# The experts' weights loaded and split at the last turn of the loop, the first inputs loaded at once, and the clears spread over the split of the other weights

### What does this kernel compute?

```python
x = x + jnp.tanh(g_xattn[0]) * _L0_xattn_ref(_layernorm(x), ctx_1024, ctx_1024, mask_Bx1xSxS2_ik1)
x = x + jnp.tanh(g_ffn[0]) * _L0_ffn_ref(_layernorm(x), L0_ffn_Wg, ..., L0_ffn_b2)
x = x + jnp.tanh(g_xattn[1]) * _L1_xattn_ref(_layernorm(x), ctx_1024, mask_BxS2_ik0, L1_xattn_q_w, ...)
x = x + jnp.tanh(g_ffn[1]) * _L1_ffn_ref(_layernorm(x), ..., L1_ffn_ew1, L1_ffn_ew2)
# _L1_ffn_ref, the part whose weights the change moves (ew1: 8 x 256 x 256, ew2: 8 x 256 x 256)
h = jax.nn.gelu(jnp.einsum('nd,edh->neh', xf, ew1), approximate=False)
y = jnp.einsum('neh,ehd->ned', h, ew2)
routed_out = jnp.einsum('ned,ne->nd', y, comb)
```

### What does the change do?

The experts' weights leave the set-up. A callback runs on SyncE before the last turn (`groups`): it loads `ew1` as f32 into the key stacks and `ew2` into `prob`. After the turns ScalarE and VectorE split them in four quarters straight into the query stacks, where TensorE reads them; VectorE's share stands ahead of the tables. The DRAM tensor `experts_w` is gone. SyncE no longer waits for the clears ahead of the first turn; the waits stand at the first writes into the stacks. GpSimd clears the key stacks at once, the first query stack after the first chunk is split, and the second one, with its constant rows, after the first group's `inverse_std`.

```diff
@@ turns
             run_turn(groups - 1, l0=False, l1=True, pre=False, f1=True)
+            if last:
+                last()
             run_turn(groups, l0=False, l1=False, pre=False, f1=True)
@@ SyncE
-            for c, names in enumerate(CHUNKS + [("ew1",), ("ew2",)]):
-                if c >= 2:
-                    sp.wait_ge(w_high, c - 1)
-                    sp.wait_ge(w_low, c - 1)
+            for c, names in enumerate(CHUNKS):
...
-            for c in range(2):
-                sp.wait_ge(w_high, 3 + c)
-                sp.wait_ge(w_low, 3 + c)
-                for part in range(2):
-                    sp.dma_start(experts_w[part, :, c * EXPERTS:(c + 1) * EXPERTS], saved[2 * c + part])\
-                        .then_inc(experts_saved, 16)
...
+                    else:
+                        sp.wait_ge(base_stored.sem, base_stored.before(1))
                     sp.dma_start(x_ln[:, :, :], xg[i + 2]).then_inc(xl_loaded.sem, 16)
...
+                    else:
+                        sp.wait_ge(stacks_cleared, 3)
                     sp.wait_ge(lo["qa"].sem, lo["qa"].at(i + 2, KT - 1))
                     stack_queries(i + 2, 0)
...
-            sp.wait_ge(stacks_cleared, 3)
-            turns(run_turn, sp.Fori)
-            for part in range(2):
-                sp.dma_start(EW[part], experts_w[part]).then_inc(experts_loaded, 16)
+            def load_experts():
+                sp.wait_ge(st_ready[1].sem, st_ready[1].at(groups - 1, UNITS - 1))
+                for t in range(KT):
+                    sp.dma_start(experts_in[t], a["ew1"][t * P:(t + 1) * P, :]).then_inc(w_loaded[2], 16)
+                sp.wait_ge(av_done[1].sem, av_done[1].at(groups - 1, UNITS - 1))
+                rows_ = a["ew2"].rearrange("(c t p) n -> c p t n", c=2, p=P)
+                for c in range(2):
+                    sp.dma_start(experts_in[2 + c].rearrange("p (t n) -> p t n", n=D), rows_[c])\
+                        .then_inc(w_loaded[3], 16)
+
+            turns(run_turn, sp.Fori, load_experts)
@@ GpSimd
-            pool.wait_ge(w_low, 4)
-            for l in range(2):
-                pool.memset(QF[l][:, :], 0.0).then_inc(stacks_zeroed, 1)
-            pool.wait_ge(experts_saved, 4 * 16)
             for l in range(2):
                 pool.memset(KF[l][:, :], 0.0).then_inc(stacks_cleared, 1)
-            pool.wait_ge(stacks_zeroed, 2)
-            pool.wait_ge(stacks_cleared, 2)
-            pool.memset(QF[1][ROWS_AUG:ROWS_AUG + 8, :], KEY_OFF).then_inc(stacks_cleared, 1)
+
+            pool.wait_ge(w_low, 1)
+            pool.memset(QF[0][:, :], 0.0).then_inc(stacks_cleared, 1)
+
+            def clear_queries1():
+                pool.wait_ge(w_low, 2)
+                pool.memset(QF[1][:, :], 0.0).then_inc(stacks_cleared, 1)
+                pool.wait_ge(stacks_cleared, 4)
+                pool.memset(QF[1][ROWS_AUG:ROWS_AUG + 8, :], KEY_OFF).then_inc(stacks_cleared, 1)
+                pool.wait_ge(stacks_cleared, 5)
...
                         inverse_std(i + 2, "a")
+                        if not l0:
+                            clear_queries1()
@@ TensorE
-            pe.wait_ge(experts_loaded, 2 * 16)
+            pe.wait_ge(w_high, 6)
+            pe.wait_ge(w_low, 6)
@@ ScalarE
-            for c in range(2):
-                act.wait_ge(w_loaded[2 + c], 16)
-                act.activation(saved[2 * c], stage[c][:, :], ACT.Copy, scale=S_W).then_inc(w_high, 1)
             act.wait_ge(setup_done, 1)
-            act.wait_ge(experts_saved, 4 * 16)
...
             turns(run_turn, act.Fori)
+            for c in range(4):
+                act.wait_ge(w_loaded[2 + c // 2], 2 * 16)
+                act.activation(EW[0][:, c * (EXPERTS // 2):(c + 1) * (EXPERTS // 2)], experts_in[c], ACT.Copy, scale=S_W)\
+                    .then_inc(w_high, 1)
@@ VectorE
-            for c in range(2):
-                dve.wait_ge(w_high, 3 + c)
-                dve.scalar_tensor_tensor(out=saved[2 * c + 1], in0=stage[c][:, :], scalar=S_W, in1=saved[2 * c],
-                                         op0=ALU.mult, op1=ALU.subtract).then_inc(w_low, 1)
-            dve.wait_ge(w_low, 4)
+            dve.wait_ge(w_low, 2)
             dve.memset(idle[:, :], 0.0).then_inc(setup_done, 1)
...
             turns(run_turn, dve.Fori)
+            for c in range(4):
+                cols = slice(c * (EXPERTS // 2), (c + 1) * (EXPERTS // 2))
+                dve.wait_ge(w_high, 3 + c)
+                dve.scalar_tensor_tensor(out=EW[1][:, cols], in0=experts_in[c], scalar=S_W, in1=EW[0][:, cols],
+                                         op0=ALU.mult, op1=ALU.subtract).then_inc(w_low, 1)
```

More of the change, by code:

```diff
@@ L110, in build @@
     ydram = nc.dram_tensor("ydram", (tiles * TILE, D), F32, kind="Internal").ap()
-    experts_w = nc.dram_tensor("experts_w", (2, P, 2 * EXPERTS), F16, kind="Internal").ap()
     with ExitStack() as ctx:
@@ L136, in build @@
         PL = prob[:, 3072:4096].bitcast(F16).rearrange("p (b n) -> p b n", b=4)
-        saved = [KF[0], KF[1], prob[:, 0:2048].bitcast(F16), prob[:, 2048:4096].bitcast(F16)]
+        experts_in = [KF[0].bitcast(F32), KF[1].bitcast(F32), prob[:, 0:2048], prob[:, 2048:4096]]
         hid = sb("hid", [P, 4096], F32)
@@ L292, in build @@
         setup_done = sem("setup_done")
-        experts_saved = sem("experts_saved")
-        stacks_zeroed = sem("stacks_zeroed")
         stacks_cleared = sem("stacks_cleared")
@@ L366, in build @@
         spare_filled = sem("spare_filled")
-        experts_loaded = sem("experts_loaded")
         r_loaded = [signal(f"rows_loaded{p_}", range(2), 16) for p_ in range(2)]
@@ L407, in build, with turns @@
         block = ctx.enter_context(nc.Block())
-        def turns(run_turn, loop):
+        def turns(run_turn, loop, last=None):
             run_turn(-2, l0=False, l1=False, pre=True, f1=False)
@@ L443, in _ @@
                 sp.dma_start(dst, src).then_inc(small_loaded, 16)
-            for c, names in enumerate(CHUNKS + [("ew1",), ("ew2",)]):
-                if c >= 2:
-                    sp.wait_ge(w_high, c - 1)
-                    sp.wait_ge(w_low, c - 1)
+            for c, names in enumerate(CHUNKS):
                 at = 0
                 for name in names:
-                    n = W_COLS[name][1] if name in W_COLS else EXPERTS
+                    n = W_COLS[name][1]
                     k = a[name].shape[0] // P
@@ L503, in run_turn @@
                         sp.wait_ge(st_ready[1].sem, st_ready[1].at(i - 1, UNITS - 1))
+                    else:
+                        sp.wait_ge(stacks_cleared, 5)
                     sp.wait_ge(lo["k"].sem, lo["k"].at(i, KT - 1))
```

### Where does the old version spend its time?

How to read it: one execution, slowest core, us unless ns; L and a number is a source line. 1 busy time by engine, 2 the same in 40 slices (tenths; PEclk the granted TensorE clock), 3 DMA queues, 4 the chain that set the end, 5 groups by cost and what they waited for, 6 DMA issues and landing times. The chain is left out here.

```text
span 4422.6 us, 116490 instructions
## 1 busy us (share of the span) xinstructions
PE 3498.2 (79%) x40080; PEld 2573.5 (58%) x40081; DVE 2871.9 (65%) x8100; ACT 2399.8 (54%) x4287; POOL 2656.4 (60%) x3097
## 2 busy tenths in 40 slices
PE   0898888888899988898898988889888759998000
PEld 0566666666666666666666666666666547776000
DVE  2577677777777776777777777767776555555333
ACT  1566666666666666666666666666666425554000
POOL 3466666666665666666666666666656455554776
PEclk9999999999999999999999999999999879999555
DMA  4333333333333333333333333333331144444666
GB/s 144 92 92 94 95 86 93 94 87 86 86 86 91 93 86 86 86 86 92 94 88 87 92 95 87 95 97 86 91 86 45 44 165 147 146 146 143 202 202 189
DMA packets 291134, 462.13 MB, mean 104 GB/s; under 512 B 39974, under 2 KB 164668, under 8 KB 289596
## 3 DMA queue, kind: packets, MB, share of 16 engines
q1 hardware_dynamic: 252220, 350.18, 28.5%
q0 software_dynamic: 38400, 104.91, 8.2%
HBM read 257.82 MB, written 178.26 MB: 99 GB/s over the span
## 5 line engine op out<-in xcount | busy, mean ns | idle before, releaser
L640 POOL TENSOR_TENSOR prob<-prob 128x512 f16<-128x512 f32 x1024 | 1206.8, 1188 | 185.0 <-ACT prob L1151 182.4
L1409 DVE TENSOR_REDUCE negmax<-ps 128x4 bf16<-128x512 f32 x1024 | 700.4, 684 | 617.8 <-PE ps L780 613.5
L1149 ACT ACTIVATE prob<-ps,lnP 128x512 f32<-128x512 f32 x1024 | 700.8, 684 | 236.0 <-PE ps L810 234.7
L1151 ACT ACTIVATE prob<-ps,lnP 128x512 f16<-128x512 f32 x1024 | 704.8, 688 | 0.0
L831 PE MATMUL ps<-V_h,prob 128*128 128x17 f16 x8192 | 468.9, 172 | 38.9 <-DVE mT L1414 30.8
L831 PEld LDWEIGHTS ps<-V_h,prob 128*128 128x128 f16 x8192 | 418.2, 97 | 108.8 <-issue 37.6
L780 PE MATMUL ps<-key_stack,query_stack 128*128 128x128 f16 x4096 | 410.9, 225 | 16.5 <-DMA query_stack<-queries_laid_out 10.0
L807 PE MATMUL ps<-mT,pick 128*128 128x128 bf16 x4096 | 413.6, 226 | 13.1 <-ACT prob L1151 11.9
L831 PE MATMUL ps<-V_l,prob 128*128 128x17 f16 x4096 | 409.1, 171 | 0.0
L810 PE MATMUL ps<-query_stack,key_stack 128*128 128x256 f16 x2048 | 408.5, 283 | 0.0
L716 POOL DMA_INDIRECT x_after_a<-slot_rows,ridx x272 | 257.5, 947 | 227.7 <-PE ps L1067 180.8
(11 more groups left out here) (281 smaller groups left out, 9346.4 us busy)
## 6 DMA issues: line engine op xcount, KB each, us to landing
query_stack<-queries_laid_out SPq DMA_DIRECT2D x384, 128.0 KB, 4.0
key_stack<-keys_laid_out SPq DMA_DIRECT2D x192, 256.0 KB, 3.8
ydram<-x_ln SPq DMA_DIRECT2D x136, 256.0 KB, 2.1
x_ln<-in_x SPq DMA_DIRECT2D x32, 512.0 KB, 4.1
ctx_in<-in_ctx SPq DMA_DIRECT2D x32, 512.0 KB, 3.8
queries_laid_out<-Q_h SPq DMA_DIRECT2D x64, 256.0 KB, 2.2
queries_laid_out<-Q_l SPq DMA_DIRECT2D x64, 256.0 KB, 2.5
x_in<-in_x SPq DMA_DIRECT2D x32, 512.0 KB, 5.4
```

What stands on the lines that cost most here:

```text
L640: pool.tensor_tensor(PL[:, v % 4, :], P32[:, v % 4, :], PH[:, v % 4, :], ALU.subtract)\
L1149: act.activation(P32[:, v % 4, :], src, ACT.Exp, bias=lnP[:, :], scale=scale)\
L1151: act.activation(PH[:, v % 4, :], src, ACT.Exp, bias=lnP[:, :], scale=scale)\
L1409: dve.tensor_reduce(negmax[:, k % 2, 4 * r:4 * r + 4], ps[:, SQ, :].rearrange("p (c k) -> p c k", c=4), AX, ALU.max, negate=True).then_inc ...
```

### How long did it take before?

| | |
|---|---|
| time, median of 3 runs | 4422.78 us (4422.36 to 4424.69) |
| the profiled execution: its time, its span | 4424.34 us, 4422.6 us |
| PE busy | 3498.2 us, 79% of the span |
| DVE busy | 2871.9 us, 65% |
| POOL busy | 2656.4 us, 60% |
| ACT busy | 2399.8 us, 54% |
| SyncE's DMA queue (q1) | 350.18 MB, 28.5% of 16 engines |
| GpSimd's DMA queue (q0) | 104.91 MB, 8.2% |

### What was expected?

The prediction took the serial stretches before and after the pipelined loop as what the change acts on: 4422.8 - 48.6 + 8.9 = 4383.1 us, taken as 4384 for clears beside VectorE, range 4374 to 4396.

### Faster or slower?

Change in run time: -0.82%.

The changed kernel took 4386.85 us (median of 4 runs, 4384.72 to 4390.11) against 4423.57 us before, a ratio of 0.9918 (95% interval 0.99 to 0.9935). The forecast was 4384 us with a range of 4374 to 4396. A second set of runs gave 4387.15 us.

The account below looks back on a forecast made before the run.

Parts of the forecast that it names:

- Both ends are serial and carry over whole: Start and end, outside the pipelined loop: both stretches are serial, and the loop should carry the start's 48.6 us gain whole.
- The start gains 48.6 us, and clears beside VectorE's work cost 1 or 2 us of it: Set-up: first normalisation moves from 88.04 to 39.4 us, gaining 48.6; clears beside VectorE may cost 1 or 2 us.
- whether GpSimd would be done in time: Set-up: GpSimd clears the first query stack from 30.1 to 37.0 us, in time for the normalisation near 39.4 us.
- the 39.4 of the prediction: Set-up: VectorE is free at 33.4 us, and ScalarE's first normalisation starts 6.0 us later, near 39.4 us.
- The experts' splits cost 8.9 us behind the loop: After the last turn: VectorE's four quarter splits stand ahead of the tables and add 8.9 us, wholly on the path.
- the loads and ScalarE's halves would be hidden: Around the last turn: the experts' weight loads and ScalarE's halves have that turn's slack and should be hidden.
- The clock as the way to a slower kernel: TensorE in the loop: mean clock 0.02 lower adds some 75 us, about 4459 us; chance of slower by over 0.2% 0.02.
- the splits ahead of the tables that release GpSimd's padding: Behind the last turn: VectorE's quarter splits stand ahead of its tables, whose end releases GpSimd's padding; 8.9 us on the path.

### Why was the prediction right, and where its sum was off?

The kernel became 36.7 us faster (4423.57 to 4386.85 us) where 38.8 were forecast (4422.8 to 4384). The main cause of the measured outcome is the start: the first normalisation moved from 88.04 to 44.14 us. Of these 43.9 us, 17.7 came from the experts' weights leaving the set-up, and 26.2 from clears and first loads that no longer stand in a row: with both of these put back, and the experts' weights left at the end, the first normalisation started at 70.31 us. Against the gain stand 8.8 us of VectorE splits behind the loop. 43.9 - 8.8 = 35.1 us, and the medians show 36.7 us and, in the second set, 35.4 us (4422.5 to 4387.15).

**Both ends are serial and carry over whole.** Right. From the first normalisation to the end of VectorE's last turn the profiled executions took 3457.3 us before and 3454.3 and 3455.2 us after. With the clears and first loads back in a row it took 3455.3 us, and with the clears written in half the elements 3455.1. So the loop's length doesn't follow the start; that it was 1 to 3 us longer in the one profiled execution before the change is not explained. With only the start put back, the normalisation came 26.2 us later and the time rose by 27.9; with the clears halved, they fell by 4.9 and 4.6 us.

**The start gains 48.6 us, and clears beside VectorE's work cost 1 or 2 us of it.** This is the term that was mis-sized: the forecast of 4384 us held 0.9 us for it (4383.1 to 4384). The start gained 43.9 us, so the clears cost 4.7. With the two measured terms the sum is 4422.8 - 43.9 + 8.8 = 4387.7 us, and 4386.85 was measured. The prediction asked whether GpSimd would be done in time, and it was: GpSimd was idle for 3.22 us before the first group's statistics reached it. It didn't ask which VectorE instructions stand still during a clear. Two did: a copy of 8 columns took 6.90 us in place of 0.17, which put the weight split off by 1.6 us, and the mask's compare took 3.95 us in place of 0.43, 3.5 us more. From the compare's end to the normalisation it then took 5.20 us in place of 5.58, and 1.6 + 3.5 - 0.4 makes the 4.7. With the same bytes cleared as f32, in half the time, the first normalisation started at 39.25 us, beside the 39.4 of the prediction, and the kernel took 4382.6 us: the two instructions do wait for the clears. VectorE's two weight splits took 7.19 us in all, although the second ran beside a clear as well, so it depends on the instruction and not on the engine alone. The runs show the wait and not what in the chip is shared. The Trainium skill, "SBUF — State Buffer", section "Who interferes with whom", gives a reason: VectorE and GpSimd share a port pair, the one that issues first has it for the whole instruction and the other blocks fully, a cast or a `tensor_scalar` can take the pair, and an instruction with two SBUF inputs collides with a GpSimd instruction that reads SBUF, not with one that only writes it. A clear only writes; the trace agrees in all three cases (6.90, 3.95 and an unchanged 7.19 us).

**The experts' splits cost 8.9 us behind the loop.** Right in size: 8.81 us from 3498.40 to 3507.21, and the tables then took 15.74 us, where they took 15.75 before. With VectorE's splits removed (ScalarE then set the low halves of the weights to zero) the kernel took 4379.28 us, 7.9 less than the changed kernel. That the loads and ScalarE's halves would be hidden was right too: the loads were issued at 3458.59 and 3463.90 us, and ScalarE began at 3493.14 without a wait.

**The clock as the way to a slower kernel.** The prediction feared that less rest at the start would lower TensorE's mean clock in the loop by 0.02. It didn't: the granted clock was 0.94 or 0.95 all through the loop in both kernels, 0.910 after and 0.912 before over the whole execution, and the loop took no longer.

**Behind the loop the two engines hold each other up as well.** The prediction put the splits ahead of the tables that release GpSimd's padding. With the tables made first, the padding overlaps the splits, yet only 0.6 us came back in the median (4386.52 us) and 3.4 us at GpSimd's first gather of rows. Four of GpSimd's pads took 2.80, 1.85, 1.90 and 1.90 us beside the splits in place of 1.00, which is 4.5 of the 8.8 us. Why the median shows less than the profiled executions (2.7 us) is not settled; single executions of either kernel differ by about 3 us.

### What carries over to other kernels?

Work that was moved off a serial stretch here gained what the trace shows, since the pipeline behind it only started earlier. Take the gain from the first instruction that needs the inputs, and charge what is put back by the same reading at the other end. When clears or indirect DMAs of GpSimd are moved beside VectorE's work, go through VectorE's instructions one by one: even a copy of 8 columns stood still for 6.7 us, until two clears were over. A clear of f16 zeros written as f32 words took half the time, and here that recovered what the overlap had lost (4.9 us at the first normalisation).

### What was not expected of the hardware?

- A clear's time goes by its elements in a partition: 8192 f16 took 6.92 us on 128 partitions and 6.92 us on 8, and the same bytes as 4096 f32 took 3.51 us, as long as 4096 f16 (3.50 us).
- An indirect DMA on GpSimd, whose offsets lie in SBUF, took 1.85 to 2.80 us beside VectorE's `scalar_tensor_tensor` with two SBUF inputs and 1.00 us without it, and each of the four ended 0.8 to 0.9 us after the end of such an instruction. The Trainium skill, "SBUF — State Buffer", section "Who interferes with whom", infers that descriptor generation does not wait for a `tensor_tensor` with both inputs in SBUF, which takes only the read side of the shared pair; beside these four two-input instructions it did, and the measurement decides. That the read of the offsets is what waits was not tried.
- A 128x4 `tensor_tensor` of GpSimd that began at 3498.73 us in the changed kernel took 2.02 us, until about the start of VectorE's second quarter split (3500.60 us); without the split beside it, with the tables first, it took 0.19 us. By the same section of the Trainium skill a GpSimd instruction that reads SBUF does collide with two SBUF inputs on VectorE, and here the trace agrees.
